# An attention and expert layer: routing pieces and scattered rows placed in other steps, and some score products issued twice

### What is the reference?

```python
def layer(x):                                  # 16 x 512 x 128
    Q, K, V = heads(x @ Wq.T + bq), heads(x @ Wk.T + bk), heads(x @ Wv.T + bv)
    probs = softmax(einsum('bhqd,bhkd->bhqk', Q, K) / sqrt(8))
    z = probs.at[:, :, :, 0].set(0.0)          # key 0 taken out
    z = z / clip(z.sum(-1, keepdims=True), 1e-9)
    combined = probs + 0.5 * (z - probs)
    x = layernorm(x + (combined @ V) @ Wo.T + bo)
    logits = x @ gate_w.T
    weights, selected = phi_routing(logits)    # two experts of 8 and their weights
    y = sum_e wte[:, e] * ((silu(x @ w1[e].T) * (x @ w3[e].T)) @ w2[e].T)
    return layernorm(x + y)
```

### What was edited?

Four things are moved or loosened and one is added. The six routing parts of VectorE go to other steps, and ScalarE's two pieces of the routing one step earlier. VectorE's reciprocals come one pair of steps earlier, and its transpose of the summed values into TN waits for the fifth of the six counted steps of the normalisation and no more for the sixth. GpSimd's second half of the scatter goes from the second unit of a sequence to the third, and one of its waits for VectorE asks for two steps fewer. Added: the score product with i % 4 == 2, which stands ahead of the value products of an odd step, is issued twice with the same operands to the same bank, in those steps that have no product of BEHIND (and not in the first pair).

```diff
-        ROUTE = {(0, 2): 0, (0, 4): 1, (0, 6): 2, (0, 7): 3, (1, 6): 4, (2, 4): 5}
+        ROUTE = {(0, 0): 0, (0, 2): 1, (0, 4): 2, (1, 4): 3, (2, 0): 4, (2, 4): 5}
+        def with_product_behind(g, w):
+            return w == 0 or (g, 2 * w + 1) in BEHIND
...
-                nc.tensor.matmul(bank, KS[b % 2][0:KR + MR, h, P * c:P * (c + 1)],
-                                 QS[b % 2][0:KR + MR, h, :], start=True, stop=True).then_inc(s_ring_ready, 1)
+                for n in range(2 if i % 4 == 2 and not with_product_behind(g, i // 4) else 1):
+                    last = nc.tensor.matmul(bank, KS[b % 2][0:KR + MR, h, P * c:P * (c + 1)],
+                                            QS[b % 2][0:KR + MR, h, :], start=True, stop=True)
+                last.then_inc(s_ring_ready, 1)
...
-                    if (g, k) == (0, 3) and is_seq(b - 2):
+                    if (g, k) == (0, 2) and is_seq(b - 2):
                         magnitudes(b - 2)
-                    if (g, k) == (0, 7) and is_seq(b - 2):
+                    if (g, k) == (0, 6) and is_seq(b - 2):
                         routing_exp(b - 2)
...
                 if g == 0 and b > 0:
-                    dve.wait_ge(s_norm, NORM * b)
+                    dve.wait_ge(s_norm, NORM * (b - 1) + 5)
...
-                        if (g, k) in ((1, 2), (1, 4)):
-                            reciprocals(b - 1, k // 2 - 1)
+                        if (g, k) in ((1, 0), (1, 2)):
+                            reciprocals(b - 1, k // 2)
...
-                        pool.wait_ge(s_rt, RT * (b - 2) + 14)
+                        pool.wait_ge(s_rt, RT * (b - 2) + 12)
...
                         count_rows(b - 2)
-                    if is_seq(b - 3):
-                        scatter(b - 3, 1)
                     if is_seq(b + 2) and b + 2 > 0:
                         split_qk(b + 2, 1)
                 if g == 2:
+                    if is_seq(b - 3):
+                        scatter(b - 3, 1)
                     if is_seq(b - 1):
                         residual(b - 1)
```

### What did one profiled run look like?

One profiled execution on the slowest core, in us unless ns is written; L12 is line 12 of the kernel. 1 busy time (PEld: TensorE's weight loads), 2 busy tenths in 40 slices (PEclk: granted clock), 3 DMA queues, 4 the chain that ended last, 5 costly groups with the idle time before them and its releaser, 6 DMA issues. The chain is left out here.

```text
span 1304.8 us, 23022 instructions
## 1 busy us (share of the span) xinstructions
PE 1162.7 (89%) x7053; PEld 557.0 (43%) x7053; DVE 930.9 (71%) x1344; ACT 804.8 (62%) x1595; POOL 681.2 (52%) x983
## 2 busy tenths in 40 slices
PE   5898998889889888888898888889999999999986
PEld 2222222222122222222222222227898999999962
DVE  6778999888788988978979789965454554443335
ACT  1377877767577777766767677775443344434636
POOL 4224357664566656656566565456545533333335
PEclk7889999999799999989989899989999999999998
DMA  6433434333333343343433434424343433331137
GB/s 180 129 106 92 120 99 113 108 105 100 109 103 98 109 108 116 106 124 93 117 101 93 129 95 136 132 73 107 80 87 79 100 80 76 80 75 43 41 125 274
DMA packets 170073, 138.42 MB, mean 106 GB/s; under 512 B 84563, under 2 KB 146647, under 8 KB 169952
## 3 DMA queue, kind: packets, MB, share of 16 engines
q1 hardware_dynamic: 160064, 117.22, 33.6%
q0 software_dynamic: 8688, 18.14, 4.1%
q10 hardware_dynamic: 1200, 1.57, 0.4%
HBM read 94.59 MB, written 42.19 MB: 105 GB/s over the span
## 5 line engine op out<-in xcount | busy, mean ns | idle before, releaser
L788 ACT ACTIVATE probs_sb<-ring_ps 128x512 f32<-128x512 f32 x1024 | 555.2, 598 | 202.0 <-PE ring_ps L601 195.9
L974 DVE TENSOR_REDUCE rowmax_sb<-mx_ps 128x4 f32<-128x2048 f32 x256 | 583.9, 2281 | 108.1 <-PE mx_ps L590 106.0
L601 PE MATMUL ring_ps<-region_sb 74*128 74x512 bf16 x1024 | 326.6, 400 | 13.4 <-DMA region_sb<-negmax_parts_sb 11.8
L613 PE MATMUL acc_ps<-probs_sb,values_sb 128*32 128x512 f32 x2048 | 285.2, 631 | 22.4 <-DVE TN_sb L983 22.4
L1533 POOL DMA_INDIRECT y_d<-probs_sb,values_sb x135 | 132.4, 981 | 197.5 <-DVE probs_sb L1272 168.6
L601 PEld LDWEIGHTS ring_ps<-region_sb 74*128 74x128 bf16 x1024 | 80.6, 98 | 347.3 <-ACT probs_sb L788 248.8
L890 ACT ACTIVATE xT_sb<-region_sb 128x512 f32 x78 | 49.1, 630 | 191.4 <-PE mx_ps L716 190.1
L590 PE MATMUL mx_ps<-k_maxima_sb,q_maxima_sb 32*128 32x512 bf16 x1024 | 105.5, 402 | 60.5 <-DVE rowmax_sb L974 58.9
L1461 POOL DMA_INDIRECT rows_d<-sent_sb,pos_sb x128 | 126.2, 986 | 47.6 <-issue 46.0
L1280 DVE TENSOR_TENSOR probs_sb<-mx_ps,probs_sb 128x1024 f32<-128x1024 f32 (+1 forms) x78 | 84.3, 1081 | 78.1 <-PE mx_ps L716 78.1
L732 PE MATMUL ring_ps<-region_sb,probs_sb 128*128 x1080 | 136.0, 278 | 2.5 <-DVE probs_sb L1280 2.4
(11 more groups left out here) (180 smaller groups left out, 1176.1 us busy)
## 6 DMA issues: line engine op xcount, KB each, us to landing
region_sb<-k_parts_d SPq DMA_DIRECT2D x64, 288.0 KB
region_sb<-q_parts_d SPq DMA_DIRECT2D x60, 288.0 KB
k_parts_d<-k_parts_sb SPq DMA_DIRECT2D x48, 256.0 KB, 2.5
k_maxima_sb<-k_parts_d SPq DMA_DIRECT2D x256, 32.0 KB
probs_sb<-y_d SPq DMA_DIRECT2D x32, 256.0 KB, 5.1
q_maxima_sb<-q_parts_d SPq DMA_DIRECT2D x244, 32.0 KB
values_sb<-rows_d SPq DMA_DIRECT2D x57, 132.0 KB, 2.3
q_parts_d<-q_parts_sb SPq DMA_DIRECT2D x16, 384.0 KB, 2.8
```

The costliest lines, as they stand in the source:

```text
L601: nc.tensor.matmul(bank, KS[b % 2][0:KR + MR, h, P * c:P * (c + 1)], QS[b % 2][0:KR + MR, h, :], start=True, stop=True).then_inc(s_ring_re ...
L613: last = nc.tensor.matmul(acc_ps[VW * j:VW * (j + 1), 0, :], VE[b % 2][:, c, HG * g + j, :], PT[u % 2][:, j, c, :], start=(c == 0), stop=( ...
L788: nc.scalar.activation(PT[u % 2][:, i // QC, i % QC, :], ring_bank("st", u, i), ACT.Exp, scale=SCALE).then_inc(s_ring_done, 1)
L974: V.tensor_reduce(rowmax[u % 2][:, :].rearrange("p (j c) -> p j c", c=QC)[:, :, c], mx_ps[:, :, :], axis=AXX, op=ALU.max, negate=True).the ...
```

### What were the times without the change?

| | us |
|---|---|
| median of 3 runs | 1300.94 |
| lowest and highest | 1298.67, 1303.69 |
| profiled execution, its own time | 1306.58 |
| profiled execution, span | 1304.8 |
| TensorE (PE) busy | 1162.7 (89%) |
| TensorE weight loads (PEld) busy | 557.0 (43%) |
| VectorE (DVE) busy | 930.9 (71%) |
| ScalarE (ACT) busy | 804.8 (62%) |
| GpSimd (POOL) busy | 681.2 (52%) |

### Faster or slower?

The edit saved 4.8% of the run time.

| | before | after |
|---|---|---|
| median of 4 runs, us | 1299.86 | 1237.35 |
| lowest and highest, us | 1298.67, 1303.69 | 1236.27, 1242.3 |
| span of the profiled execution, us | 1304.8 | 1234.9 |
| mean granted clock in it | 0.957 | 0.987 |

The ratio is 0.952, 95% interval 0.949 to 0.956: 62.5 us faster. The forecast was 1263 us with 1244 to 1285 as the range, so the kernel got faster, as forecast, by more than the range allows.

What follows compares the result with a forecast made beforehand. The prediction held no engine full in the attention stage: steps turn on VectorE's reduction and the maxima products, lengthened by waits from GpSimd's order. Terms: 1301 - 32 (waits) - 8 (clock) + 2 (duplicates) = 1263 us, range 1244 to 1285.

Steps and rivals of the forecast that it cites:

- The waits: Attention stage, TensorE: moving the scatter frees the negated maxima and xT transfers, removing up to 11.8 and 12.3 us.
- The deduction for waits that take some back: Attention stage: of about 38 us of removed waits only 32 counted, since other waits take some back.
- VectorE's waits for attn: Attention stage: earlier reciprocals and the looser wait on the normalised sums remove 9.2 us of VectorE waiting.
- the spreading of the routing parts: Attention stage, VectorE: spreading crowded small operations to other steps may give some 5 us.
- The clock: TensorE's clock in the attention stage: fewer slow stretches like the 10 us at 0.66, counted as 8 us gained.
- The doubled products: TensorE's score products: 112 duplicates of 0.2 us, 24 us, nearly all hidden in waits for the reduction; 2 us against.
- The rival of a slower end: Attention stage: duplicates lengthen every step and freed waits return elsewhere; 1325 us, say 1315; chance of slower 0.04.

Runs made afterwards that it cites:

- four issues: The changed kernel with the 112 doubled score products issued four times instead of twice: 1254.5 us, 17.2 us over the changed kernel.

### Why the prediction fell short

The main cause of the outcome is the order of GpSimd's and VectorE's pieces, not the doubled products. GpSimd's work in the second unit of a sequence was a chain (reciprocals on VectorE, normalisation, counting, four indirect transfers, the key split, then on the queue the negated maxima and xT), and TensorE stood at its end, 3.3 us in each of ten sequences. With all pieces moved but no doubled product the kernel took 1236.7 us, where the kernel before took 1304.1 us on the same chip; with the doubled products too it took 1237.4 us.

**The waits.** In ten of the sequences TensorE waited for the transfer of the negated maxima and then for the load of xT. The prediction named both waits and what they hung on, and sized them at 24.1 us from two lines of the view of waits (11.8 us for the negated maxima, 12.3 us for xT). This is the step that failed most: the term was 9 us too small. At full clock a sequence with the waits took 52.5 us and one without scatters, and so without the waits, 49.2 us: 3.3 us in each of ten sequences, 33 us. The line that named xT had only 8 of 12 occurrences; the others stood, most likely, as a wait of the weight load for ScalarE's negated maxima (9.5 us in 5 times), which is gone after the change. The same wait seen from its consumer was whole: ScalarE waited 22.0 us for the twelve products with xT before and 4.3 us after. The pair of waits that the timeline showed, 1.47 + 1.52 = 2.99 us, times the ten sequences would have given 30 us.

**The deduction for waits that take some back.** The prediction took 6 us off for other waits that would grow, and gave no row for it. Nothing came back: with both waits gone, the period of a sequence's last unit, in which they stood, is 12.4 us in the sequences with a scatter, the same as in the first sequences, which never had one.

**The late transpose and the routing.** VectorE's waits for attn, the normalised sums, were counted at 9.2 us and the spreading of the routing parts at about 5 us. The periods of a sequence's first and second unit (g = 0 and g = 1), in which they act, lost 10.6 and 6.3 us, so 17 for 14. The guess that the crowded routing parts cost time was right, and too small: with the reciprocals alone earlier the fifteen periods g = 0 stayed at 190.3 us, with all pieces they fell to 180.1 us (the routing parts, ScalarE's two pieces and GpSimd's looser wait together).

**The clock.** Counted at 8 us. In the ten sequences the part above 52.5 us each is 12.3 us, which is put down to stretches at the 1.2 GHz level; the last three units, where a fall after a wait of 1.26 us is seen before and none after, give up to 4.7 us more, so 12 to 17 us in the two profiled executions. The medians are 62.5 us apart; less 33 and 17 us that leaves 12.5 us for the clock and all else, so this term was too small by some 5 us, and by how much exactly stays open. The sense was right: in the changed kernel no window of 10 us from 70 to 840 us was below the full clock, and with the doubled products alone, which leave the waits, thirteen were at 0.94 or less. With the scatter alone moved, a single 0.86 us wait of TensorE for a late transpose was still followed by value products of 1.78 instead of 1.06 us, and the clock of its runs was 0.971 to 0.982; with the reciprocals earlier, which shortens that wait, it was 0.979 to 0.989, which overlaps. The Trainium skill says in "TensorE: Matmul & The Clock Gate", section "HAM oscillation — how this bites in real kernels", of a kernel of its own that its waits for transfers drop the clock and each stretch behind them starts at the lower level. The traces here agree in kind, though not every wait is followed by a fall; the page's own case has waits of 3 to 5 us, and here waits of 1.5 us and below stand at the head of slow stretches, so for this kernel the measurement decides. A further 4 us of the two profiled executions' difference comes from the start, where the clock between 60 and 70 us was 0.50 in one and 0.72 in the other. The kernels of the other runs had 0.50 to 0.72 there: the one with four issues has every part of the change and had 0.50, the one with only the scatter moved had 0.72, so it is put down to chance and not to the change.

**The doubled products.** Counted at 2 us against, for 24 us of products; in the whole time they cost nothing that was measured. Alone they gave a ratio of 0.999 (0.996 to 1.001), and taking them out left the time where it was (1236.7 and 1237.4 us). They hide where VectorE sets the step: with two more of each, 48 us more in all, the kernel lost 17 us, and next to none of that (0.7 us) in the fifteen periods g = 0, with three such steps each. The trace has the price of one, 0.215 us by six score products in 1.47 us and four in 1.04 us; the Trainium skill's figure in the same page, section "Wait — 56ns, not 53.3ns?", is 215.7 ns for 512 columns at the full clock, and the trace agrees. Whether they keep the clock up in the last units is open: added alone to the kernel before they went with 29.8 us there instead of 34.5 us, and of the three profiled executions without them but with the earlier reciprocals one had a window at 0.73 there, but two others had none below 0.87.

**The rival of a slower end.** It wanted the freed waits to return elsewhere and the doubled products to cost their time. Neither happened: the periods of all four units of a sequence got shorter in sum, and the products cost nothing in the whole.

**Two causes, one wait.** The prediction gave the removal of both transfer waits to the scatter, and to the earlier reciprocals only the waits for attn. The runs show that either removes most of the transfer waits. The scatter moved alone gave 43.6 us, and the VectorE and ScalarE pieces with the looser waits alone 51.6 us, 95 us in sum, where both together, without the doubled products, give 67.4 us on the same chip. The earlier reciprocals took 2.7 us out of the chain and the scatter 5.4 us, where the product with xT stood 3.4 to 3.7 us late.

### What carries over to other kernels?

Size a wait that recurs by its length in one clean period times the number of periods, or by the wait of its consumer, and take the releaser's name in a total only as a hint. Where an engine sits idle at the end of a chain over several engines, lay the chain out in time from a fixed mark in the period: it shows how much must go and which pieces are enough alone. In a kernel with the clock near its upper level on average, count a removed wait together with the slow stretch behind it, here a third to a half as much again (33 us, and some 12 to 17 us).

### What did the runs show of the hardware?

- The granted clock left its upper level after waits of TensorE as short as 0.86 us, in a stretch where it was busy 8.8 of 10 us; the fall is seen first in the durations (0.39 to 0.61 us for one score product, 1.06 to 1.78 us for eight value products). Not every such wait was followed by one: a pair of 1.47 and 1.52 us within 4 us of each other was not, and with the reciprocals alone earlier TensorE still waited ten times for xT, 12.9 us in all, while one window of 10 us from 100 to 840 us was below the full clock (0.83). The length of a wait alone does not tell whether a fall follows.
- Small operations on VectorE between two reductions cost less than their own time, as they run while TensorE makes the next maxima products: a step with a routing part of four operations of 0.19 us each (0.76 us) took 2.97 us (487.26 to 490.23 us, one maxima product to the next), and one without any 2.80 us (496.61 to 499.41 us in the kernel before). TensorE's wait of 0.55 us in such a step took 0.43 us of added products almost unseen: the fifteen periods g = 0 grew by 0.7 us in all.
